# An attention and FP4 feed-forward kernel: fp16 projections, half-height score tiles, direct stack fills, and weight products moved from GpSimd to VectorE

## What was changed

Seven things change together. (1) Projections are three fp16 products of split inputs. (2) The stacks hold each head half in 64 rows, so a score or maximum tile uses 64 of the 128 rows. (3) The stacks are filled from SBUF, without the store to DRAM and back. (4) The moved maxima are issued by ScalarE's queue. (5) The scales of a pair are loaded in two halves. (6) From pair 2 on VectorE makes both halves of the weights and GpSimd none; VectorE works one pair ahead instead of two, while ScalarE's cast of the codes stays two pairs ahead of TensorE. (7) The first score comes after 14 maximum tiles instead of 16, with other filler matmuls around it.

```diff
-LEAD = 2
-POOL_COLS = 1280
+LEAD = 1
-AHEAD = 8
+AHEAD = 6
...
+        def fill(eng, side, part, u, half, signal):
+            first, last = 2 * half.start, 2 * half.stop
+            for j in (((0, 1), (2,)), ((0, 2), (1,)))[side][part]:
+                eng.dma_start((q_stack, k_stack)[side][j::LANES, 4 * u + first:4 * u + last, :],
+                              qk_parts[HALF * half.start:HALF * half.stop, u, 2 * side + part, :]).then_inc(signal, 16)
...
             split_y(0)
-            weight_lo(1)
+            weights(1, 0)
             split_y(1)
+            weights(1, 1)
             split_y(2)
-            for n in range(2, PAIRS):
-                weight_lo(n)
...
-                if 4 <= p + LEAD < PAIRS:
-                    codes(p + LEAD)
+                if 3 <= p + LEAD + 1 < PAIRS:
+                    codes(p + LEAD + 1)
                 gelu_part(p)
...
+            for a in range(2):
+                nc.vector.tensor_tensor(w_ring[:, n % RING, a], code_16[:, n % 2],
+                                        scale_in[:, n % 2, a].unsqueeze(1).broadcast_to([P, 2, COLS]),
+                                        ALU.mult).then_inc(w_vector, 1)
...
+            weights(2)
             for p in range(PAIRS):
                 if p > 0:
                     inter_low(p - 1)
                 if 3 <= p + LEAD < PAIRS:
-                    weight_hi(p + LEAD)
-                if 4 <= p + LEAD + 1 < PAIRS:
-                    decode(p + LEAD + 1)
+                    weights(p + LEAD)
+                if 4 <= p + LEAD + 2 < PAIRS:
+                    decode(p + LEAD + 2)
                 inter_part(p)
...
+                    for a, b in ((0, 0), (1, 0), (0, 1)):
+                        last = nc.tensor.matmul(psum[:, bank, cols], w_16[:, u, side, a, k, :], x_16[:, k, b, cols],
+                                                start=(k == 0 and a == b), stop=(k == CK - 1 and b == 1))
...
-                nc.tensor.matmul(psum[:, 4 + n % 2, :], q_stack[:, d, t * P:(t + 1) * P], k_stack[:, e, d, :],
+                rows = slice(HALF * e, HALF * e + HALF)
+                nc.tensor.matmul(psum[:, 4 + n % 2, :], q_stack[rows, d, t * P:(t + 1) * P], k_stack[rows, d, :],
                                  start=True, stop=True).then_inc(max_mm, 1)
...
+                for i, signal in enumerate((max_hi_s, max_lo_s)):
+                    act.wait_ge(signal, d + 1)
+                    act.dma_start(q_stack[MAX_ROW + (SEEDS_K - 1) * SEED_STEP * i::HALF, d, :].rearrange("e (t q) -> e t q", q=P),
+                                 max_rows[:, i, :]).then_inc(max_in, 16)
```

More of the change, by code:

```diff
@@ L33 @@
 SLOTS = NHEAD // 2
-SEED_ROW = 48
-MAX_ROW = 51
-STACK_ROWS = 53
+LANES = 4
+SEEDS_Q, SEEDS_K = 3, 5
+SEED_STEP = 8
+MAX_ROW = 15
 SEED_Q = 1024.0
@@ L40 @@
 SCORE_SCALE = DH ** -0.5
+X_SCALE = 64.0
 Y_SCALE = 64.0
@@ L150, in build @@
         seed_k_in = sem("seed_k_in")
+        x_hi_s = sem("x_hi_s")
+        x_lo_s = sem("x_lo_s")
+        proj_hi_s = sem("proj_hi_s")
+        proj_lo_s = sem("proj_lo_s")
         qk_proj = sem("qk_proj")
@@ L153, in build @@
         qk_lo_s = sem("qk_lo_s")
-        qk_out = [[sem(f"{name}_out{u}") for name in ("q", "k")] for u in range(CK)]
+        first_in = sem("first_in")
         stack_in = [sem("stack_in0"), sem("stack_in1")]
+        k_low_in = sem("k_low_in")
+        any_mm = sem("any_mm")
         v_proj = sem("v_proj")
@@ L257, in load_packed, with load_scales @@
                 sp.dma_start(nibbles[:, n % 2, 1], packed[n]).then_inc(packed_in[n % 2], 16)
-            def load_scales(n):
+            def load_scales(n, halves=(0, 1)):
                 wait_from(sp, w_vector, vector_count(n - 2))
[L262 to L278, removed]
@@ L290, in move_maxima @@
[L290 to L295, removed]
+                wait_from(sp, w_pool, min(n - 1, POOL_PAIRS))
+                for a in halves:
+                    sp.dma_start(scale_in[:, n % 2, a], scale_dram[n, :, a].unsqueeze(0).broadcast_to(
+                        [P // SCALE_ROWS, SCALE_ROWS, COLS])).then_inc(half_in(n, a), 16)
@@ L317, in _ @@
-            for side in (1, 0):
[L318 to L333, removed]
+            load_packed(1)
@@ new lines, in _ @@
+            sp.wait_ge(k_fixed, 1)
+            sp.wait_ge(qk_hi_s, qk_count(0, 1))
+            fill(sp, 1, 0, 0, first_slots, first_in)
+            sp.wait_ge(q_fixed, 1)
+            sp.wait_ge(qk_lo_s, qk_count(0, 0))
+            fill(sp, 0, 1, 0, first_slots, first_in)
+            sp.wait_ge(first_in, 16 * 5)
+            sp.dma_start(scale_f, scales).then_inc(scale_f_in, 16)
+            for side in (1, 0):
+                for part in range(2):
+                    fill(sp, side, part, 0, last_slots, stack_in[0])
@@ new lines, in _ @@
+            maxima_landed(0)
+            sp.wait_ge(qk_hi_s, qk_count(1, 1))
+            fill(sp, 1, 0, 1, all_slots, stack_in[1])
+            sp.wait_ge(qk_lo_s, qk_count(1, 1))
+            fill(sp, 1, 1, 1, all_slots, stack_in[1])
+            sp.wait_ge(qk_lo_s, qk_count(1, 0))
+            fill(sp, 0, 0, 1, all_slots, stack_in[1])
+            fill(sp, 0, 1, 1, all_slots, stack_in[1])
+            sp.wait_ge(scale_out, 16)
+            load_scales(0, (0,))
+            maxima_landed(4)
@@ L334, in _ @@
+            load_scales(0, (1,))
+            maxima_landed(5)
+            load_scales(1, (0,))
+            maxima_landed(6)
+            load_scales(1, (1,))
+            load_packed(2)
+            maxima_landed(7)
+            load_packed(3)
+            load_scales(2)
             load_scales(3)
+            load_packed(4)
+            load_packed(5)
             for n in range(4, PAIRS):
-                load_packed(n)
                 load_scales(n)
+                if n + 2 < PAIRS:
+                    load_packed(n + 2)
@@ L347, in _ @@
             pool.dma_start(seed_dram[5:6], seed[:, 5, :]).then_inc(seed_q_out, 16)
-            nc.gpsimd.memset(seed[:, 3:5, :].bitcast(f32), pair_of(MAX_K)).then_inc(seed_fixed, 1)
-            wait_apart(pool, pool_spare, seed_fixed, 2)
-            nc.gpsimd.memset(k_stack[:, :, :, :].bitcast(f32), 0.0).then_inc(k_fixed, 1)
+            nc.gpsimd.memset(k_stack[:, :, :].bitcast(f32), 0.0).then_inc(k_fixed, 1)
+            for row in (0, SEEDS_K - 1):
+                nc.gpsimd.memset(seed[:, row, :].bitcast(f32), pair_of(MAX_K)).then_inc(seed_fixed, 1)
             pool.wait_ge(seed_q_out, 16)
@@ L362, in _ @@
                                     pattern=[[-1, P]], channel_multiplier=1).then_inc(ident_in, 1)
+            wait_apart(pool, pool_spare, seed_fixed, 3)
+            pool.wait_ge(seed_set, 1)
+            pool.wait_ge(mask_set, 1)
+            pool.wait_ge(bias_hi_s, 1)
+            pool.dma_start(seed_dram[0:5], seed[:, 0:5, :].rearrange("b r t -> b (r t)")).then_inc(seed_k_out, 16)
+            pool.wait_ge(qk_lo_s, qk_count(0, 1))
+            wait_apart(pool, pool_spare, k_fixed, 1)
+            fill(pool, 1, 1, 0, first_slots, k_low_in)
+            pool.wait_ge(seed_k_out, 16)
+            for e in range(2):
+                r = HALF * e + MAX_ROW
+                pool.dma_start(k_stack[r:r + SEED_STEP * (SEEDS_K - 1) + 1:SEED_STEP], seed_dram[0:SEEDS_K].unsqueeze(1).broadcast_to(
+                    [SEEDS_K, SLOTS, T])).then_inc(seed_k_in, 16)
             wait_apart(pool, pool_spare, scale_big, 2)
@@ L371, in _, with weights @@
             pool.dma_start(scale_dram.rearrange("n r a w -> (n r) a w"), scale_parts).then_inc(scale_out, 16)
[L373 to L387, removed]
+            def weights(n, a):
+                pool.wait_ge(half_in(n, a), 16 * (n // 2) + 16)
+                if a == 0:
+                    wait_apart(pool, pool_spare, code_s, n + 1)
+                else:
+                    wait_apart(pool, pool_spare, w_pool_hi, n + 1)
+                nc.gpsimd.tensor_tensor(w_ring[:, n % RING, a], code_16[:, n % 2],
+                                        scale_in[:, n % 2, a].unsqueeze(1).broadcast_to([P, 2, COLS]),
+                                        ALU.mult).then_inc((w_pool_hi, w_pool)[a], 1)
             def split_y(g):
@@ L442, in exponentials @@
                 wait_from(act, av_done, TT * (g - 1) + k + 1)
+                if d == 0 and k == 0:
+                    act.wait_ge(any_set, 2)
                 nc.scalar.activation(p_exp[:, k, :, i], psum[:, 2 * (k % 2):2 * (k % 2) + 2, :], ACT.Exp,
-                                     scale=SCORE_SCALE).then_inc(exp_done, 1)
+                                     scale=any_scale[:, :]).then_inc(exp_done, 1)
             def copy_av(g):
@@ L481, in _ @@
                         copy_av(d // 2 - 1)
+                    if k == MAX_STEP and d + 1 < DUOS:
+                        max_high(d + 1)
                     exponentials(d, k)
-                    if k == 0 and d + 1 < DUOS:
-                        max_high(d + 1)
+                    if k == MAX_STEP and d + 1 < DUOS:
```

(149 more changed lines are left out.)

202 lines of the change are left out of this document (105 added, 97 removed).

## The program it belongs to

```python
Q, K, V = (proj(Wq), proj(Wk), proj(Wv))
att = jnp.einsum('bhqd,bhkd->bhqk', Q, K) * (1.0 / math.sqrt(Dh))
att = att + b[0]
att = att * m + (1.0 - m) * NEG_INF
att = jax.nn.softmax(att, axis=-1)
y = jnp.einsum('bhqk,bhkd->bhqd', att, V)
...
Wg = dequant_nvfp4(gate_W_packed, gate_scales)   # likewise up and down
gate = jnp.einsum('th,nh->tn', xt, Wg)
up = jnp.einsum('th,nh->tn', xt, Wu)
gelu = jnp.tanh(0.7978845608028654 * (gate + 0.044715 * gate ** 3)) * gate * 0.5 + gate * 0.5
out = jnp.einsum('tn,hn->th', gelu * up, Wd)
x = x + out
```

## The kernel as it stood

| | before |
|---|---|
| time, median of 3 runs | 291.07 us (289.96 to 292.14) |
| span of the profiled execution | 289.7 us |
| that execution's own cores | 278.3 to 289.7 us |
| PE (TensorE matmul) busy | 236.2 us, 82% |
| DVE (VectorE) busy | 205.0 us, 71% |
| POOL (GpSimd) busy | 135.3 us, 47% |
| ACT (ScalarE) busy | 102.5 us, 35% |
| chain that ended last | PE 37%, DVE 34%, ACT 10%, DMA 8%, issue 7% |

### Its profile

How to read it: one execution, slowest core, us unless ns; L and a number is a source line. 1 busy time by engine, 2 the same in 40 slices (tenths; PEclk the granted TensorE clock), 3 DMA queues, 4 the chain that set the end, 5 groups by cost and what they waited for, 6 DMA issues and landing times.

```text
span 289.7 us, 3939 instructions; the slowest of 8 cores (278.3 to 289.7 us)
## 1 busy us (share of the span) xinstructions
PE 236.2 (82%) x1633; PEld 145.5 (50%) x1633; DVE 205.0 (71%) x209; ACT 102.5 (35%) x105; POOL 135.3 (47%) x40
## 2 busy tenths in 40 slices
PE   8885897999999948999966869575973968497596
PEld 2622422232234649777845557362762647285484
DVE  4644986577775992786969678696968769696813
ACT  2484084464657322315050422505052340505200
POOL 8129200968910870081735538182654719174400
PEclk9985788688888886888888697996898799689999
DMA  6987415400405041234252524324252433400002
GB/s 146 297 173 195 132 29 117 130 4 1 109 3 119 19 98 40 56 82 91 47 109 35 130 41 96 80 59 105 36 120 41 107 68 70 101 8 3 0 3 72
DMA packets 9537, 22.98 MB, mean 79 GB/s; under 512 B 1105, under 2 KB 6177, under 8 KB 9518
## 3 DMA queue, kind: packets, MB, share of 16 engines
q1 hardware_dynamic: 9244, 21.88, 32.6%
q0 software_dynamic: 272, 0.84, 0.9%
q10 hardware_dynamic: 2, 0.01, 0.0%
HBM read 19.79 MB, written 2.89 MB: 78 GB/s over the span
## 4 chain that ended last, share of the span: by engine, by line
PE 37%; DVE 34%; ACT 10%; DMA 8%; issue 7%; SPq 1%; DVEq 0%; ACTq 0%
DVE w_ring L554 18%; ACT code L430 10%; PE psum L723 7%; DVE w_ring L551 6%; PE psum L684 5%; PE psum L792 4%; PE psum L707 4%; PE psum L793 4%; PE psum L794 4%; DVE maxima L565 4%; DVE inter L632 3%; DMA mask_all<-mask 3%; DMA q_stack<-max_rows 2%; PE psum L806 2%; PE psum L808 2%
## 5 line engine op out<-in xcount | busy, mean ns | idle before, releaser
L383 POOL TENSOR_TENSOR w_ring<-code,scale_in 128x2560 f16<-128x2560 f16 (+1 forms) x18 | 114.4, 6355 | 104.4 <-ACT code L430 82.9
L792 PE MATMUL psum<-y_hi,w_ring 128*128 128x256 f16 (+1 forms) x288 | 77.9, 277 | 4.8 <-issue 4.8
L793 PE MATMUL psum<-y_lo,w_ring 128*128 128x256 f16 (+1 forms) x288 | 77.8, 277 | 0.0
L794 PE MATMUL psum<-y_hi,w_ring 128*128 128x256 f16 (+1 forms) x288 | 77.7, 277 | 0.0
L554 DVE TENSOR_TENSOR w_ring<-code,scale_in 128x512 f16<-128x512 f16 x14 | 63.8, 4554 | 0.0
L806 PE MATMUL psum<-w_ring,in_hi 128*128 128x256 f16 (+1 forms) x96 | 35.2, 367 | 34.8 <-DVE in_lo L638 34.8
L565 DVE TENSOR_REDUCE maxima<-psum 128x1 f32<-128x512 f32 x64 | 42.6, 687 | 19.7 <-PE psum L684 18.7
L499 ACT CAST in_hi<-inter 128x512 f16<-128x512 f32 x16 | 9.9, 618 | 116.8 <-DVE inter L632 116.8
L551 DVE TENSOR_TENSOR w_ring<-code,scale_in 128x3072 f16<-128x3072 f16 x14 | 24.6, 1758 | 24.8 <-ACT code L430 24.7
L443 ACT ACTIVATE p_exp<-psum 128x1024 f32<-128x1024 f32 x32 | 32.7, 1024 | 22.4 <-PE psum L707 22.3
L430 ACT CAST code<-code 128x3072 f16<-128x3072 fp8e4 x14 | 38.4, 2746 | 0.0
(11 more groups left out here) (69 smaller groups left out, 190.6 us busy)
## 6 DMA issues: line engine op xcount, KB each, us to landing
scale_in<-scale_halves SPq DMA_DIRECT2D x16, 768.0 KB
nibbles<-packed SPq DMA_DIRECT2D x16, 192.0 KB, 8.7
qk_rows<-qk_parts SPq DMA_DIRECT2D x4, 256.0 KB, 4.5
w_ring<-scales SPq DMA_DIRECT2D x1, 768.0 KB, 10.0
k_stack<-qk_rows SPq DMA_DIRECT2D x4, 192.0 KB, 3.9
q_stack<-qk_rows SPq DMA_DIRECT2D x4, 192.0 KB, 5.1
scale_halves<-w_ring POOLq DMA_DIRECT2D x1, 768.0 KB, 3.7
x_in<-x SPq DMA_DIRECT2D x2, 256.0 KB, 4.2
```

The costliest lines, as they stand in the source:

```text
L383: nc.gpsimd.tensor_tensor(w_ring[:, n % RING, a, :, 0:width], code_16[:, n % 2, :, 0:width], scale_in[:, n % 2, a, 0:width].unsqueeze(1).b ...
L792: nc.tensor.matmul(dst, w_hi, y_hi[:, k, rows], start=(k == 0), stop=False)
L793: nc.tensor.matmul(dst, w_hi, y_lo[:, k, rows], start=False, stop=False)
L794: last = nc.tensor.matmul(dst, w_lo, y_hi[:, k, rows], start=False, stop=(k == TT - 1))
```

## Timing with the edit

The kernel now needs 28.1% less time.

The kernel after takes 209.22 us (median of 4 runs, 208.77 to 209.69) against 291.61 us (4 runs, 289.96 to 292.35) for the kernel before: a ratio of 0.7187, 95% interval 0.7155 to 0.7219.

A forecast was written before the change was run, and what follows sets the result against it. The prediction took a ring of VectorE and ScalarE steps, held up by GpSimd, to bound the feed-forward loop, and TensorE the attention: 291 - 51 - 7 - 13 = 220 us, 8 in 10 between 207 and 240.

The forecast's parts named there:

- 51 us in the feed-forward part: Feed-forward loop: 4.6 us saved over ten pairs is 46 us, plus some 5 us in the pairs before.
- 7 us at the start: Ahead of the first maximum tile: one hop through DRAM instead of two before the seed row's DMA saves about 7 us.
- 13 us in the attention: Attention: shorter wait for moved maxima and overlapping half-height tiles on TensorE, counted together as 13 us.
- the ring: Feed-forward loop: VectorE's intermediate, ScalarE's cast (2.7 us), then both weight products on VectorE set the 12.80 us a pair.
- the 5.2 us of VectorE's low product: Feed-forward loop: read as VectorE kept off by GpSimd's 6.6 us product; without GpSimd the low half costs 1.8 us.
- 8.2 us a pair: Feed-forward loop after: VectorE's 6.6 us of work and about 1.5 us of waiting, TensorE needing nearly the same.
- The slower case: Feed-forward loop: VectorE's low half at GpSimd's pace, 8.0 us, gives 14 us a pair, about 300 us; chance slower 0.02.
- TensorE's 47.62 busy of 49.00 us: Attention before: TensorE read as busy almost throughout, to be relieved by half-height tiles that can overlap.
- VectorE's reductions then become the limit: Attention after: with half-height tiles overlapping on TensorE, VectorE's reductions set the limit; part of the 13 us.
- The 6.3 us wait for the maxima: Attention: the 6.3 us wait for the moved maxima is lost; part of the 13 us.

## Review

### Why the prediction was right, and where it was not

The prediction was 220 us, 207 to 240; measured were 209.2 us. Three terms were summed: 51 us in the feed-forward part, 7 us at the start, 13 us in the attention.

**The feed-forward part is the main cause, and the ring was read rightly.** A ring is a chain of steps that each pair of hidden blocks goes round once; here it was VectorE's intermediate, ScalarE's cast of the codes and VectorE's two weight products. The prediction took the 5.2 us of VectorE's low product for time in which GpSimd keeps VectorE off, and the cast for a step that could leave the ring. The kernel before with only this part of the change took 239.1 us against 291.1 us. GpSimd taken out alone gave 244.2 us and 9.32 us a pair, the cast alone put one pair ahead of the products 259.0 us and 10.53 us a pair; only both together reach the 7.84 us that TensorE needs. And a GpSimd product that nobody reads, added to the kernel after, took it from 209.2 to 260.3 us by stretching VectorE's products from a mean of 1751 to 3993 ns. With the cast alone put ahead, a VectorE operation of 0.57 us lasted 5.27 us when GpSimd's product came before it, while the product that had lasted 5.2 us took 0.34 us. The Trainium skill ("SBUF — State Buffer", section "Who interferes with whom") says that VectorE and GpSimd share a pair of SBUF ports, that an operation of VectorE that reads two SBUF inputs or runs in a two-port mode and a GpSimd operation that reads SBUF block each other for a whole instruction, and that the one issued first goes first. By that rule the wait moves with the order of issue, and the trace agrees: in the loop before, VectorE's high product took its 1.76 us, then GpSimd's ran on and the low one lasted 5.24 us.

**This term was mis-sized: 51 us forecast, 61.7 us measured** from the last product with V to the end, on the two cores that the profile pages of before and after show. The step reckoned 8.2 us a pair, by VectorE's work and its waits; it is 7.84 us, set by TensorE without a gap (the step had put TensorE's need at about 8.4 us), and VectorE, busy 6.51 us, has time left. It also counted ten pairs at 12.8 us; the trace of before has eleven turns of 12.81 us, on the slow core and on the others alike, so that 54.7 us came from them instead of 46. For the pairs ahead of them 5 us were put in, and about 7 came. Six of these are the same hold once more, on the way into the loop (VectorE and GpSimd in the kernel before, core 3):

```profile
96.47 5.75 POOL L383 TENSOR_TENSOR w_ring<-code,scale_in 128x2560 f16<-128x2560 f16 x1
97.36 6.47 DVE L543 CAST code<-code 128x3072 f16<-128x3072 fp8e4 x1
...
103.98 5.01 POOL L383 TENSOR_TENSOR w_ring<-code,scale_in 128x2560 f16<-128x2560 f16 x1 [1.76 <-DVE code L543]
104.03 0.42 DVE L579 TENSOR_TENSOR y_f<-psum,y_rec 128x256 f32<-128x256 f32 x1
104.93 4.35 DVE L624 TENSOR_TENSOR y_lo<-y_f,y_hi 128x256 f16<-128x256 f32 x1 [0.47 <-ACT y_hi L488]
```

With GpSimd alone taken out of the kernel before, that cast takes 1.76 us and the last of these products 0.42 us, and the way from the last product with V to the loop's first intermediate product falls from 14.0 to 7.9 us on the same core; in after it takes 8.05 us. The slower case that the prediction named, VectorE's low half at GpSimd's pace, 8.0 us, did not come: it takes 1.75 us. Its "about 300 us" was also summed wrongly: 1.2 us more on ten pairs, with the 20 us of the other two terms still gained, would be some 283 us.

**The start came out, 8.5 us for 7 forecast.** The prediction expected one hop through DRAM less ahead of the first maximum tile. That tile starts at 15.55 us instead of 24.06 us, still right behind the seed rows. Their transfer is issued at 11.02 us instead of 17.87, where it came behind the stores of Q and K to DRAM and the fills from there. No run takes this part of the change alone, so how much the hop, the fp16 projections and the other queue each gave is not shown.

**The attention's 13 us came out, 12.5 us on the pages' cores, but by luck: two thirds are not the gain that was reasoned for.** The step read TensorE's 47.62 busy of 49.00 us as its load. The core of that row (core 3) had a granted clock of 0.79 in that stretch. Busy time by stretch of core 5 of the kernel before, in the same execution (span, then the busy us of TensorE, its weight loads, VectorE, ScalarE and GpSimd, the granted clock, the DMA share, GB/s):

```profile
50.00:99.00 49.00, 42.72 (x417) 18.56 (x416) 41.01 (x55) 27.89 (x35) 34.82 (x12) 1.00 0.29 64
```

At a granted clock of 1.00, the attention, from first score to last product with V, took some 54 us before and 49 to 50 us after: a gain of 4 to 5 us. The other 8 us are the page's core losing its low clock. The 4 to 5 us are the half-height tiles: in the kernel after with tiles of 128 rows the attention took 54.7 us on a core at 1.00, with TensorE busy 54.5 of them, and the kernel 3.6 us more. That VectorE's reductions then become the limit, as the step said, is so only in part: in after VectorE is busy 44.4 and TensorE 46.7 of 49.85 us there (core 0, at 1.00), and the reductions have 20% of the chain of waits of the attention. The 6.3 us wait for the maxima was said to go; 3.6 us of it stay.

**What stays open.** With the feed-forward part alone, six cores ended at 214.6 to 219.9 us and two, at a mean clock of 0.87, at 236 us; these two kept 0.81 through the attention and, while TensorE had no gap, up to 172 us of the loop, and had 1.00 from 180 us on. In the six executions of that kernel two to all eight cores had such a mean clock, always in pairs (0 and 1, 2 and 3, and so on); in one, four cores had 0.81 and the time was 252.7 us. In the executions of the kernel after no core was under 0.99. So of the 30 us between 239.1 and 209.2 us about 12 us are the new front's own work (projections, stacks and attention), by cores with a mean clock of 0.98 and more (218.1 us median there, 206 us in after); the rest goes with the slow cores. Why they keep a low clock, and which part of the new front keeps them from it, no run tells apart: neither the removal of the filler matmuls (211.8 us, clocks of 0.95 to 0.98) nor full-height tiles (212.8 us, 0.99 to 1.00) brought it back. Before, the loop hid it: the ring turned at 12.81 us on the slow core and on the others alike.

### What to carry to other kernels

When a VectorE operation takes far longer than a larger one of its kind, look at what GpSimd runs at that moment, and at whether both end together: work given to GpSimd is then not help but a lock, and doing it on VectorE (1.75 us here) can be cheaper than sharing it (5.2 us). When two engines pass a step to and fro in every iteration, sum the ring, not the busy shares: one iteration more of distance took a 2.76 us cast off it. And before a busy share is called a limit, read the granted clock beside it, on more than one core.

### What the runs showed that was not expected

The lock is no matter of one operation: with GpSimd's product started 0.24 us ahead of it, an integer operation on 768 words per partition on VectorE lasted 5.26 us instead of 0.57 us. Nor does it hit every operation: beside such a product of GpSimd (103.98 to 108.99 us in the lines above), VectorE's product of PSUM and one SBUF tile took 0.42 us, and the one of two SBUF tiles right after it 4.35 us instead of 0.42. The kernel after still has it once: during its attention GpSimd makes the weights of the first pairs, and the integer operation, begun 0.29 us after one of these products, lasts 6.26 us. Two cores with TensorE busy without a gap from 112 to 180 us still had a granted clock of 0.82 and 0.83 and 0.13 us instead of 0.11 us for each 256-column product, while six cores of the same execution, with the same program, had 1.00.
